# A recommendation tower on one core: the first batch pair gathers four more tables, and the order at both ends is changed

## What was changed

- The two 10-chunk tables stand third and fourth of the small ones; before they were the last two.
- Pair 0 looks up only small tables 0 to 5. Of tables 6 to 9 its rows are gathered, by eight more gathers (four tables, two tiles) that stand between those of tile 0 and of tile 1; they are transposed and copied like the others. All ten tables are still loaded and split before the loop, which looks all of them up.
- The clearing of `inter`, and all block copies of units 0 and 1 of pair 0, are on ScalarE; VectorE had the clearing and half of the copies. Loads, splits of weights, transposes and products of pair 0 stand in another order; `w2` is loaded once all of `w1` is split.
- In pair 7, `multiply(1)` and the copies of tile B stand in another order; of the four blocks of each of the last two units ScalarE copies two (three before); layer 1's last two chunks go to banks of their own; and layer 2 waits for layer 1 chunk by chunk, there as in the loop.

```diff
-TABLE_CHUNKS = [8] * 8 + [10] * 2
+TABLE_CHUNKS = [8, 8, 10, 10, 8, 8, 8, 8, 8, 8]
+EXTRA = 4
+FIRST = SMALL - EXTRA
+TURN_ORDER_0 = ["A0", "S2", "A1", "S4", "A2", "A3", "A4", "X0", "X1", "B0", "B1", "B2", "B3", "B4"]
...
+def compared(k, g):
+    return k if isinstance(g, int) and g == 0 else g * SMALL - EXTRA + k
...
+        def extra_rows(s, i):
+            return hid1[:, 2 * s + i // 2, (i % 2) * DIM:(i % 2 + 1) * DIM]
@@ SyncE @@
+            for k in range(3):
+                load_ids(k, 1)
+            for j in range(SLOT):
+                if j >= 3:
+                    sp.wait_ge(w1_split, j - 2)
                 sp.dma_start(stage_w1(j), w1[:, j, :]).then_inc(w1_in[j], 16)
+                if j == 2:
+                    load_ctx(0)
+                    load_ids(3, 1)
...
+            sp.wait_ge(w1_split, SLOT)
+            sp.dma_start(w2_sb[:, :, :], w2).then_inc(weights_in, 16)
@@ GpSimd, behind the gathers of tile 0 @@
+                if t == 0:
+                    for x in range(2):
+                        for i in range(EXTRA):
+                            k = FIRST + i
+                            gather(extra_rows(x, i), small_tables[k].rearrange("p (c d) -> (p c) d", d=DIM),
+                                   x * EXTRA + i, extra_in[x])
@@ TensorE @@
+            def transpose_extra(s):
+                pe.wait_ge(extra_in[s], 16 * EXTRA)
+                bank = bank_of(f"X{s}", 0)
+                for i in range(EXTRA):
+                    last = nc.tensor.transpose(bank[:, i * P:(i + 1) * P], extra_rows(s, i), ident[:, :])
+                last.then_inc(extra_done, 1)
...
             def layer2(s, g):
-                pe.wait_ge(layer1_out, (g + 1) * H_CHUNKS)
                 for j in range(H_CHUNKS):
+                    if s == 0 and j >= 1:
+                        pe.wait_ge(layer1_out, g * H_CHUNKS + (j + 1))
@@ TensorE, in pair(g, final) @@
+                else:
+                    transpose(1, 1, g)
+                    layer2(1, g - 1)
+                    transpose(1, 2, g)
+                    transpose(1, 3, g)
+                    multiply(1, g)
+                    transpose(1, 4, g)
@@ TensorE, pair 0 @@
-            for k in range(0, SMALL, 2):
+            for k in range(0, FIRST, 2):
                 pe.wait_ge(table_split, k + 1)
                 look_up_even(k, 0)
                 pe.wait_ge(table_split, k + 2)
                 look_up_odd(k + 1, 0)
...
+                transpose(0, k // 2, 0)
+            transpose(0, 3, 0)
             transpose(0, 4, 0)
+            transpose_extra(0)
+            multiply(0, 0)
+            transpose_extra(1)
             transpose(1, 0, 0)
-            multiply(0, 0)
+            multiply(1, 0)
             transpose(1, 1, 0)
-            multiply(1, 0)
+            look_up_even(0, 1)
             transpose(1, 2, 0)
-            look_up_even(0, 1)
+            look_up_odd(1, 1)
             transpose(1, 3, 0)
-            look_up_odd(1, 1)
             transpose(1, 4, 0)
+            pe.wait_ge(table_split, SMALL)
             pe.wait_ge(w1_split, SLOT)
             pe.wait_ge(weights_in, 16 * 4)
@@ TensorE, behind pair 7 @@
-            for c in range(H_CHUNKS):
-                layer1(c, g)
+            layer1(0, g)
+            layer1(1, g)
+            layer1(2, g, ps_t[0])
+            layer1(3, g, ps_t[1])
+            pe.wait_ge(layer1_out, g * H_CHUNKS + 2)
@@ ScalarE, pair 0, behind high_table(9) @@
             copy_tile(0, 4, 0)
+            act.wait_ge(zero_made, 1)
+            act.wait_ge(table_split, SMALL)
+            nc.scalar.copy(inter[:, :, :].rearrange("p m b -> p (m b)"), zero[:, :].to_broadcast([P, SLOT * WIDE])
+                           ).then_inc(inter_zero, 1)
+            copy_extra(0)
             act.wait_ge(sides_in, 16)
-            for j in range(SLOT):
+            high_weights(0)
+            high_weights(1)
+            high_weights(2)
+            unit(0, 0, range(QUADS))
+            copy_extra(1)
+            copy_tile(1, 0, 0)
+            split_high(0, 0)
+            unit(1, 0, range(QUADS))
+            copy_tile(1, 1, 0)
+            split_high(1, 0)
+            for j in range(3, SLOT):
                 high_weights(j)
-            tile_b(0)
+            copy_tile(1, 2, 0)
+            copy_tile(1, 3, 0)
+            copy_tile(1, 4, 0)
@@ VectorE, pair 0, behind split_table(4) @@
+            compare(5, 0)
             split_table(5)
-            compare(5, 0)
-            split_table(6)
-            split_table(7)
-            compare(6, 0)
-            split_table(8)
-            compare(7, 0)
-            split_table(9)
-            dve.wait_ge(table_split, SMALL)
-            nc.vector.memset(inter[:, :, :], 0.0).then_inc(inter_zero, 1)
-            compare(8, 0)
-            compare(9, 0)
+            for n in range(FIRST, SMALL):
+                split_table(n)
             compare(0, 1)
             compare(1, 1)
...
```

More of the change, by code:

```diff
@@ L27 @@
 LARGE = FEATURES - SMALL
+EXTRA = 4
+FIRST = SMALL - EXTRA
+IDS_AT = 2 * EXTRA
 TURNS = (LARGE + 3) // 4
@@ L31 @@
 TURN_BANK["S0"] = TURN_BANK["B1"]
+TURN_ORDER_0 = ["A0", "S2", "A1", "S4", "A2", "A3", "A4", "X0", "X1", "B0", "B1", "B2", "B3", "B4"]
+TURN_BANK_0 = dict(zip(TURN_ORDER_0, [TURN_BANK[name] for name in TURN_ORDER]), S0=TURN_BANK["S0"])
 PAIR_TURNS = len(TURN_ORDER)
-A_TURNS = TURN_ORDER.index("A4") + 1
 STAGES = 4
@@ L41, in turn_slots, with turns_of, behind_first @@
     return min(4, LARGE - 4 * k)
+def turns_of(g):
+    first = isinstance(g, int) and g == 0
+    return (TURN_ORDER_0, TURN_BANK_0) if first else (TURN_ORDER, TURN_BANK)
 def turns_until(name, g):
-    return (g + 1) * PAIR_TURNS + TURN_ORDER.index(name) + 1
+    return (g + 1) * PAIR_TURNS + turns_of(g)[0].index(name) + 1
 def turns_before(name, g):
[L49 to L53, removed]
-    return g * PAIR_TURNS + same[-1] + 1
+    order, bank = turns_of(g)
+    at = order.index(name)
+    same = [i for i in range(PAIR_TURNS) if bank[order[i]] == bank[name]]
+    if same[0] < at:
+        return (g + 1) * PAIR_TURNS + max(i for i in same if i < at) + 1
+    return g * PAIR_TURNS + same[-1] + 1
+def behind_first(name, g):
+    order, bank = turns_of(g)
+    return name == [turn for turn in order if bank[turn] == bank["S0"]][0]
+def compared(k, g):
+    return k if isinstance(g, int) and g == 0 else g * SMALL - EXTRA + k
 def tower(nc, ids, ids_small, large_tables, small_tables, ctx_t, w1, w1_sides, b1, w2, b2, w3, out):
@@ L71, in tower @@
         sides = sb("sides", [P, 2, SLOT])
+        zero = sb("zero", [P, 1])
         row_int = sb("row_int", [P, 8 + 10], int32)
@@ L109, in tower @@
         const_zero = sem("const_zero")
+        zero_made = sem("zero_made")
         const_made = sem("const_made")
@@ L114, in tower @@
         looked_up = sem("looked_up")
+        extra_done = sem("extra_done")
+        extra_in = [sem(f"extra_in_{s}") for s in range(2)]
         rows_in = [[sem(f"rows_in_{s}_{k}") for k in range(TURNS)] for s in range(2)]
@@ L144, in stage_w1 @@
         def stage_w1(j):
-            at = (hid1, hid1, w2_sb, w2_sb, hid2, hid1, hid1)[j]
-            first = (0, 2, 0, 2, 0, 0, 2)[j]
-            return at[:, first:first + 2, :].rearrange("p c b -> p (c b)")
+            at = (w2_sb[:, 0:2, :], w2_sb[:, 2:4, :], hid2[:, :, :])[j % 3]
+            return at.rearrange("p c b -> p (c b)")
+        def extra_rows(s, i):
+            return hid1[:, 2 * s + i // 2, (i % 2) * DIM:(i % 2 + 1) * DIM]
         def chunks_of(table, k):
@@ L159, in load_ids @@
             def load_ids(k, g):
-                n = g * SMALL + k
-                if n >= IDS:
-                    sp.wait_ge(onehot_ready, n - IDS + 1)
+                if (k, g) == (0, 1):
+                    sp.wait_ge(onehot_ready, compared(IDS, 0) + 1)
+                elif g > 0 or k >= IDS:
+                    before = (k - IDS, g) if k >= IDS else (k + (IDS if g > 1 else 0), g - 1)
+                    sp.wait_ge(onehot_ready, compared(*before) + 1)
                 sp.dma_start(ids_wide[:, k % IDS, :],
@@ L173, in load_ctx @@
                 sp.dma_start(inter[CTX_AT:P, SLOT - 1, :], ctx_t[:, g * WIDE:(g + 1) * WIDE]).then_inc(ctx_in, 16)
-            sp.dma_start(ids_sb[:, 0:2 * LARGE], ids[:, 0:2 * LARGE]).then_inc(ids_first, 16)
+            sp.dma_start(ids_sb[:, 0:IDS_AT + 2 * LARGE], ids[:, 0:IDS_AT + 2 * LARGE]).then_inc(ids_first, 16)
             load_ids(0, 0)
+            load_table(0)
             load_ids(1, 0)
-            load_table(0)
             load_table(1)
-            for k in range(2, IDS):
-                load_ids(k, 0)
+            load_ids(2, 0)
             load_table(2)
+            load_ids(3, 0)
             load_table(3)
-            for n in range(STAGES, SMALL):
-                if n + 1 < SMALL:
-                    load_ids(n + 1, 0)
+            load_ids(4, 0)
+            sp.wait_ge(table_split, 1)
+            load_table(4)
+            load_ids(5, 0)
```

(190 more changed lines are left out.)

18 lines of the change are left out of this document (6 added, 12 removed).

## What the kernel has to compute

```python
# 27 tables of 1,000 to 125,000 rows x 128, ids (2048, 27), dense_ctx (2048, 16), all fp32/int32
e = stack([tbl_f[ids[:, f]] for f in range(27)], axis=1)      # (2048, 27, 128)
z = einsum('bnd,bmd->bnm', e, e)[:, i, j]                     # i, j = triu_indices(27, k=1): 351 dot products
h = concatenate([z, dense_ctx], axis=1)                       # (2048, 367)
h = maximum(h @ W_top1 + b_top1, 0)                           # 512
h = maximum(h @ W_top2 + b_top2, 0)                           # 256
y = h @ W_top3                                                # (2048, 1)
```

## Where the time went without the edit

| | before |
|---|---|
| median of 3 runs | 396.69 us (396.57 to 399.46) |
| the profiled execution: its time, its span | 398.65 us, 396.7 us |
| granted TensorE clock, mean of the span | 0.966 of full |
| TensorE matmul / weight load busy | 343.7 us (87%) / 323.8 us (82%) |
| VectorE busy | 293.0 us (74%) |
| ScalarE busy | 191.0 us (48%) |
| GpSimd busy | 264.0 us (67%) |

### Its profile

The page is one execution under the profiler, slowest core; times in us unless marked ns, Lnnn a source line. Parts: engine busy times, 40 slices in busy tenths (PEclk is TensorE's granted clock), DMA queues, the critical chain, the costliest instruction groups (busy, mean ns, idle before and its releaser), DMA issues.

```text
span 396.7 us, 14609 instructions
## 1 busy us (share of the span) xinstructions
PE 343.7 (87%) x6288; PEld 323.8 (82%) x6288; DVE 293.0 (74%) x378; ACT 191.0 (48%) x515; POOL 264.0 (67%) x280
## 2 busy tenths in 40 slices
PE   0765676799899999999999999999999999999566
PEld 0764666699789998899889988999889988998465
DVE  4798788677688787977698679878797769773521
ACT  2345157453358327552566425833665156544740
POOL 6787777777777777777777777777777777710000
PEclk9999796899999999999999999999999999999869
DMA  5989149533323432333333332244234333200000
GB/s 177 279 254 323 48 114 157 125 87 85 96 58 77 109 90 69 77 93 85 87 80 77 94 97 57 75 105 91 66 79 96 85 87 80 71 18 2 6 0 2
DMA packets 24233, 37.24 MB, mean 94 GB/s; under 512 B 6672, under 2 KB 17552, under 8 KB 24208
## 3 DMA queue, kind: packets, MB, share of 16 engines
q0 software_dynamic: 8704, 17.84, 19.0%
q1 hardware_dynamic: 15360, 18.92, 17.9%
q10 hardware_dynamic: 144, 0.12, 0.1%
HBM read 36.85 MB, written 0.01 MB: 93 GB/s over the span
## 4 chain that ended last, share of the span: by engine, by line
PE 75%; DVE 10%; ACT 5%; DMA 4%; issue 4%; SPq 0%; DVEq 0%; ACTq 0%
PE ps_t L247 36%; PE ps_h L286 14%; PE ps_g L272 12%; DVE onehot L488 9%; PE ps_h L294 7%; PE ps_t L262 6%; DMA stage<-small 4%; ACT inter L136 2%; ACT emb L379 1%; DVE table_l L496 1%; DMA hid<-w 1%; ACT table_h L401 1%; ACT w_sb L405 0%; ACT inter_h L392 0%; SPq L163 0%
## 5 line engine op out<-in xcount | busy, mean ns | idle before, releaser
L230 POOL DMA_INDIRECT rows<-tbl,ids_sb x272 | 263.1, 967 | 84.0 <-issue 80.8
L488 DVE TENSOR_TENSOR onehot<-ids_wide,ps_rows 128x2048 fp32r<-128x2048 int32 (+1 forms) x80 | 190.0, 2390 | 41.9 <-PE ps_t L247 37.7
L247 PE MATMUL ps_t<-onehot,table_h 128*128 128x256 f32 x672 | 176.9, 299 | 28.1 <-DVE table_l L496 13.9
L247 PE MATMUL ps_t<-onehot,table_l 128*128 128x256 f32 x672 | 170.7, 290 | 0.0
L247 PEld LDWEIGHTS ps_t<-onehot,table_h 128*128 128x128 f32 x672 | 133.5, 199 | 32.3 <-issue 22.0
L247 PEld LDWEIGHTS ps_t<-onehot,table_l 128*128 128x128 f32 x672 | 133.9, 199 | 0.0
L136 ACT COPY inter<-ps_g 27x112 f32<-27x112 f32 x320 | 77.0, 241 | 44.1 <-PE ps_g L272 39.6
L136 DVE COPY inter<-ps_g 27x112 f32<-27x112 f32 x192 | 50.1, 261 | 27.3 <-PE ps_g L272 25.1
L272 PE MATMUL ps_g<-emb 128*27 128x27 f32 x4096 | 53.3, 195 | 15.4 <-issue 6.1
L272 PEld LDWEIGHTS ps_g<-emb 128*27 128x27 f32 x4096 | 44.6, 106 | 25.7 <-issue 20.9
L372 ACT COPY emb<-ps_t 128x512 f32<-128x512 f32 x33 | 27.8, 841 | 63.6 <-PE ps_t L247 63.5
(11 more groups left out here) (22 smaller groups left out, 75.4 us busy)
## 6 DMA issues: line engine op xcount, KB each, us to landing
ids_wide<-ids_small SPq DMA_DIRECT2D x80, 128.0 KB
rows<-tbl,ids_sb POOLq DMA_INDIRECT x272, 2.8
stage<-small SPq DMA_DIRECT2D x8, 512.0 KB, 9.4
stage<-small SPq DMA_DIRECT2D x2, 640.0 KB, 8.5
hid<-w SPq DMA_DIRECT2D x5, 256.0 KB, 8.6
w_sb<-w SPq DMA_DIRECT2D x2, 256.0 KB, 8.9
w_sb<-w SPq DMA_DIRECT2D x1, 512.0 KB, 4.1
inter<-dense_ctx SPq DMA_DIRECT2D x8, 32.0 KB, 1.8
```

What stands on the lines that cost most here:

```text
L230: nc.gpsimd.indirect_dma_start(rows[:, s, i, :], None, large_tables[i], bass.IndirectOffsetOnAxis(ap=ids_sb[:, t * LARGE + i:t * LARGE + i ...
L247: last = nc.tensor.matmul(to, part[:, CHUNK_AT[k] + c, :], onehot[:, k % 2, c, :], start=(c == 0 and part is table_h), stop=(c == TABLE_CH ...
L488: nc.vector.tensor_tensor(onehot[:, k % 2, 0:n, :], ids_wide[:, k % IDS, :].unsqueeze(1).to_broadcast([P, n, WIDE]), ps_rows[:, first:firs ...
```

## Forecast, written ahead of the run

TensorE looked like the bound, but after the change GpSimd's gathers were to set the end: last copy over at 362.0 us, 22.6 us behind it, giving 384.6, plus 1.4 for unseen waits: 386.0 us, range 382.5 to 391.0.

## On the chip

Change in run time: +4.4%.

| | before | after |
|---|---|---|
| median | 396.63 us (394.62 to 399.46, 4 runs) | 415.18 us (414.0 to 417.11, 4 runs) |
| ratio, 95% interval | | 1.0436 (1.0391 to 1.0482) |
| the profiled execution: its time, its span | 398.65 us, 396.7 us | 417.11 us, 415.1 us |
| granted TensorE clock, mean of the span | 0.966 of full | 0.926 of full |
| TensorE matmul / weight load busy | 343.7 / 323.8 us | 341.7 / 321.1 us |

What follows compares the result with a forecast made beforehand.

Steps and rivals of the forecast that it cites:

- the last copy of `emb` over at 362.0 us: End of the last pair's transposes: last gather starts at 357.9 us, lands at 360.7, is transposed and copied 1.3 us later.
- the loop's rounds keep their length: In the loop: unstated assumption that the rounds take as long as before, a change of nothing.
- the loop starts at 60 to 61 us, some 10 us earlier: Ahead of the loop: first pair's 42 gathers land by 58 us; transpose, copy and last-loaded weights follow; start was 70.28.
- a look-up of 7.70 us on the chain: In the first pair: counted as removed, among four of ten look-ups with their four comparisons.
- the gathers, gaining eight, then set the end: On GpSimd: eight more gathers add 10.2 us, TensorE gains 10 us, and the 19 us of slack are used up.
- 2.5 of the 25.1 us behind the last copy of `emb` go: Behind the loop: VectorE takes about 2.1 us of ScalarE's block copies, earlier layer 2 may give 0.4; 22.6 us are left.
- The strongest way to the other side: On GpSimd: gathers slowed to 1.32 us each, last starting at 371.3 us, kernel ending at 398; no chance of its own.

## Review

### Why the prediction was wrong

The main cause of the slowdown is where TensorE's loop body lies in its code. The change takes four tables' look-ups out of the code ahead of the loop, so the body begins 115 instructions earlier, and in that place parts of it are loaded again while it loops: 18 transfers of 16 KB on an instruction queue from 120 to 320 us, where the kernel before has none. The changed kernel, otherwise untouched, with the body moved back by waits in TensorE's idle time took 1.0029 times the kernel before (0.9989 to 1.0068) instead of 1.0436: some 16 us of the 18.5 are the place of the code. The kernel before with its body moved to a like place took 1.0409 times its own time, with the same two slow rounds and as many transfers; there 5.5 us of it came from a later start, by the added waits.

Against the forecast there is a second cause, the start. The forecast of 386.0 us had the last copy of `emb` over at 362.0 us, and it was over at 390.06: of these 28 us the six rounds made 17.7, and the start, at 71.97 us for 60 to 61, some 11. With both mended as far as was tried, the code moved back and the weights split ahead of a comparison, the kernel took 394.2 us, still above the range of 382.5 to 391.0.

Point by point:

- **That the loop's rounds keep their length.** The prediction does not say it, but its sum needs it: what the start gains was to reach the end undiminished. This is the step that cost the most: it put at nothing, without a reason, what turned out as 17.7 us. The work of a round did stay: without the reloads the rounds take 42.75 to 43.00 us from the second on (42.57 to 43.07 before). With the reloads, the rounds from the second to the fifth lost 15.2 us. Around the beginnings of the third and the fifth TensorE stopped four times with nothing in the profile that it waited for, 2.21, 3.81, 2.46 and 4.17 us, 12.7 us of it; the rest fits the lower clock behind them (0.90 and 0.93 in these two rounds, 1.00 in the second and the fourth). The first round lost another 2.3 us, for a cause that was not followed up.
- **That the loop starts at 60 to 61 us, some 10 us earlier.** It started at 71.97, where it had been 70.28. I took the start from the gathers alone, and counted as removed a look-up of 7.70 us on the chain, which was two look-ups of 20 matmuls each. The gathers were close, though late: the last of the first pair starts at 59.4 us, where I had 55.2, since five gathers between 18 and 37 us, while tables were being loaded, came 1.94 to 2.27 us after the one before, where most came 1.25 us after it. But the loop waits for the load of `w2`, and that load for all splits of `w1`; loads and splits of `w1` had been on the chain of the kernel before too. In VectorE's queue the comparison for table 2 of pair 1 stood ahead of four of the splits (in the kernel after it starts at 59.48 us and takes 2.82, and the first of these splits on the chain comes at 62.84); that comparison waits for a look-up, that look-up for a bank, and that bank for a copy on ScalarE behind 32 block copies of 0.25 us each. With this one comparison put behind the splits, on top of the moved code, the start came at 66.87 us for 72.03, and the kernel went from 1.0029 to 0.9911 of the time before (0.9873 to 0.995). What is left between 66.87 and the forecast 60 was not tried; the chain shows the block copies until 54.4 us and the last two loads, 2.73 and 4.99 us.
- **That the gathers, gaining eight, then set the end.** They did not. The pace was as I put it (280 gathers from 3.1 to 359.7 us, 1.278 us each), but the loop never came near it: 27 us of slack after the change. In the variant with the code moved back and the splits first, the fastest, 3 us are left (last rows landed at 363.1 us, transposed at 366.4), so this bound is real but stands behind the others.
- **That 2.5 of the 25.1 us behind the last copy of `emb` go.** From the last copy of `emb`, over at 390.06 us, to the end it is 25.0 us. ScalarE's block copies did get fewer, but `multiply(2)` and `multiply(3)` now stop twice in the middle, 1.42 and 1.72 us, where they stopped once for 1.58, and VectorE's eight copies of a unit, 2.1 us, are the last thing before layer 1's final split. With the code moved back and the splits first, the same stretch took 24.6 us, with stops of 1.64 and 2.00. What that variant did gain behind the loop, 62.46 us for 65.60, lies ahead of this stretch, where the transposes of the last pair have their new order.
- **The strongest way to the other side** that I named, gathers slowed to 1.32 us, was not the one that came.

That the place is the cause is shown in both directions. Why that place, and why every second round, is not: two places were tried. A body of 1,617 or 1,618 instructions that begins 1,013 instructions from the start of the program as built stayed loaded; begun at 898 or at 1,154, it was loaded again. The stops suggest more. In the changed kernel, and in the kernel before with its body moved, they come after 32 of the 128 matmuls of the loop's first `multiply`, some 67 instructions into the body (a matmul is two instructions here, its weight load and itself: the trace has 787 and 788 of them in the changed kernel's second round), which is 965 and 1,221 from the start of the program; in the kernel before, in the first round, after 102 of them, some 207 in, at 1,220; in the changed kernel, in the first round, after 10 of the 128 of the next `multiply` (2.84 us), some 323 in, at 1,221; in the changed kernel with its body moved back, in the first round, after 80 of the 128 of that `multiply`, some 463 in, at 1,476. All of these lie within one instruction of 965, 1,221 or 1,477, which are 256 apart. If these are ends of 256-instruction blocks, the body reaches by some 14 instructions into an eighth block where it was loaded again, and lies within seven where it stayed. That is a reading of the stops and was not tested; no rule follows from two places.

### What to carry to other kernels

When a change adds or removes instructions ahead of a long loop, the loop moves in the code, and its rounds can change though their work does not (the third round of the kernel before went from 42.75 to 48.58 us when the body was moved by 141 instructions): cut the loop into rounds and look for instruction transfers and for stops in the middle of work that waits for nothing. Test it with waits that are long fulfilled, in time in which the engine is idle, and see what they cost themselves: 230 of them held TensorE's first look-up by 3.2 us, which the loop's start did not feel, and 282 by 6.0 us, which it did. And when a piece of the chain is removed, follow the waits of what is to be last, here the weights, through every queue in its order: one comparison ahead of four splits cost 5 us of the start.

### What the runs showed of the hardware

- Where instruction transfers of 16 KB came again inside the loop (18 from 120 to 320 us in the kernel after), TensorE stopped twice in two of the rounds, for 2 to 4 us each: 2.21 us at the beginning of the third round and 3.81 within its first `multiply`, 2.46 and 4.17 us at the same places of the fifth. The same loop elsewhere in the code, in the changed kernel with its body moved back, runs from the second round on without such a transfer, and 0.67 us ahead of a round is idle there, for a copy of ScalarE. So its 1,617 instructions do stay loaded. That they are some 103 KB is an estimate, from the 16 KB of a transfer and the 256 instructions between stops. A larger body was not tried.
- In the kernel after, TensorE ran at a lower clock behind the stops around the third round's beginning (columns as for the rounds):

```profile
160.00:165.00 5.00, 3.44 (x30) 3.21 (x28) 4.80 (x9) 2.76 (x8) 3.78 (x5) 1.00 0.21 55
165.00:170.00 5.00, 0.53 (x32) 0.43 (x32) 3.06 (x2) 0.00 (x0) 3.78 (x5) 0.58 0.53 95
170.00:175.00 5.00, 5.00 (x111) 4.84 (x112) 1.04 (x4) 3.09 (x13) 3.78 (x5) 0.50 0.31 72
```

The granted clock fell to a mean of 0.58 in the stretch of the stops, in which TensorE was busy for 0.53 us of 5, and stood at 0.50 for the five microseconds behind it, in which TensorE was busy throughout.
- The first round of the loop was longer than the 42.8 us of an undisturbed one in every kernel, 44.3 to 51.3 us, and not in the order of the other rounds: 51.31 us in the changed kernel with its body moved back, whose later rounds are as short as before. This was not followed up.
